# Low parts of five weight pieces: from VectorE to GpSimd, with a scaling on ScalarE

## The chip, the core and the metric

The kernel runs on one core of one Trainium2 chip. The metric is the device time of one execution in microseconds (us), the median of several runs. A core has five engines with queues of their own: TensorE (PE in the profile; its weight loads are PEld), VectorE (DVE), ScalarE (ACT), GpSimd (POOL) and SyncE (SP), which here issues the transfers. Each engine works through its queue in order and waits on semaphores that others raise.

## What is computed

A block of a transformer on 8 batches of 512 rows of 256 numbers: attention, then a mixture of experts, each with normalisation before and after and a residual sum.

```python
x = x + _layernorm(_L0_attn_ref(_layernorm(x), wq, bq, wk, bk, wv, bv, wo, bo))   # 16 heads of 16, causal mask
x = x + _layernorm(_L0_ffn_ref(_layernorm(x), Ws, bs, Wg, Wu, Wd))
# in _L0_ffn_ref: 8 experts, the best 2 of a row, D = 256, F = 688
logits = xt @ Ws + bs
topk_w, topk_idx = jax.lax.top_k(logits, K)
g = jnp.einsum('td,edf->tef', xt, Wg)
u = jnp.einsum('td,edf->tef', xt, Wu)
h = jax.nn.silu(g) * u
y = jnp.einsum('tef,efd->ted', h, Wd)
```

The expert weights Wg, Wu and Wd come in float32. The kernel holds each weight, scaled by 256, as the sum of two float16 parts: the high part is the rounded value, the low part is the scaled value minus the high part.

## The kernel before

The attention is cut into 32 groups: 8 batches of 512 rows with 4 groups of 4 heads each. A group has 12 steps. In a step TensorE makes a bank of transposed scores, ScalarE takes their exponentials (L984), and for the group two further on TensorE makes the scores once more and VectorE takes their row-maxima (L1155; for the 19th group and later ones L1168). Three times in a group, after the 4th, 8th and 12th exponential, GpSimd cuts the mask's triangle out of the exponentials (`cut`, L748 to L760); TensorE multiplies by the values only after the cut. A row-maximum lets TensorE go on with the scores, so a late row-maximum on VectorE holds up TensorE, and with it ScalarE. What stands in which step is written out by hand in tables (`AT_FINISH`, `AT_SLOTS`, `EARLY_AT` and others): in a batch's second group VectorE adds a bias to the projection output `y` of the batch before (L1187), which ScalarE has just taken out of PSUM in two halves (L900), and prepares a normalisation whose power GpSimd takes (L700); at the end of the fourth group it writes the routing slots (L1276 to L1287), which GpSimd's scatter (L145) waits for.

Between all this the 24 weight pieces are split: piece n is of expert n // 3, and n % 3 tells gate (wg), down (wd) or up (wu). A piece lands in one of two stages in SBUF, by n's parity, as 128 partitions of 2 x 688 (gate, up) or 1536 (down) float32 numbers. There are two ways to split one:

- VectorE's way: ScalarE writes the high part, `high_part` (L904, its instructions on L911); VectorE then makes the low part in two halves, `low_half` (L1361), each one instruction that scales the stage and subtracts the high part (L1368 down, L1370 gate and up, where a half is one instruction of 640 and one of 48 columns).
- GpSimd's way, for the pieces in `POOLED` (L508), which are four ahead of the first batch and one of each group of the first batch: ScalarE writes the high part, then scales the stage in place, `scale_stage` (L914, L917), and GpSimd subtracts, `low_part` (L741, L745), down in one instruction and gate and up in two.

The next piece for the same stage is loaded by SyncE (`load_piece`, L542) once the low part is made. Each group of the second and third batch splits one piece (n = 12 to 19), as does the fourth batch's first group; the fifth batch's first group splits two and its second group the last one (n = 23). `HIGH_AT` and `LOW_AT` (L510, L511) give the step of the high part and the two steps of the low halves in each of a batch's four groups. Behind the last piece, VectorE and ScalarE wait until all low parts of both engines are done (L1394, L938). From the 19th group on, expert tiles are woven into the groups, and behind the last group the remaining tiles run with TensorE as the fullest engine.

Of the kernel before, what the change touches and what calls it, by code (L numbers as in the profile page):

```python
# [14 lines left out]
B, T, D = 8, 512, 256  # L15
# [3 lines left out]
G, J = 4, 4  # L19
# [131 lines left out]
def program(nc, sb, sem, spare, bank, keep, x, wq, wk, wv, wo, bq, bk, bv, bo, ws, bs, wg, wu, wd,  # L151
# [5 lines left out]
    with stack:  # L157
# [338 lines left out]
        def misc(key):  # L496
# [5 lines left out]
        EARLY = 4  # L502
# [2 lines left out]
        LAST_PIECES = len(PIECES_OF) - 1  # L505
        PIECES_AT = {(grp // G, grp % G): tuple(range(EARLY + sum(PIECES_OF[:grp]), EARLY + sum(PIECES_OF[:grp + 1])))
                     for grp in range(G * B)}
        POOLED = tuple(range(EARLY)) + tuple(PIECES_AT[0, g][0] for g in range(G))  # L508
        LOW_RANK = [sum((m in POOLED) == (n in POOLED) for m in range(n)) for n in range(PIECES)]
        HIGH_AT = (6, 0, 5, 6)  # L510
        LOW_AT = ((8, 9), (2, 3), (7, 8), (8, 9))  # L511
# [24 lines left out]
        with nc.Block() as block:  # L536
# [158 lines left out]
            def _(pool):  # L695
# [45 lines left out]
                def low_part(n):  # L741

                    pool.wait_ge(scaled_ready, LOW_RANK[n] + 1)
                    for (dst, src), (high, _) in zip(places(n, 1), places(n, 0)):
                        last = gp.tensor_tensor(dst, src, high, ALU.subtract)  # L745
                    last.then_inc(pool_low, 1)
# [43 lines left out]
                def batch(b):  # L790
                    first, in_last, scattering = b == 0, b == B - 1, b >= 2
                    for g in range(G):
                        if scattering and g == 0:
                            pool.wait_ge(slot_ready, b - 1)
                            pool.wait_ge(copy_ready, b - 1)
                        if scattering and (g, None) in AT_SCATTER:
                            scatter_rows(gp, keep, xs_dram, AT_SCATTER.index((g, None)), len(AT_SCATTER))
                        for c in range(CUTS):
                            at = (g, c)
                            if at == (0, 0) and not in_last:  # L800
                                rsqrt(1 if first else 3 * b - 1)
                            if at == (1, 1) and not first:
                                rsqrt(3 * b - (1 if in_last else 0))
                            if at == (2, 0) and not first:
                                rsqrt(3 * b + 1 - (1 if in_last else 0))
                            cut(G * b + g, c)
                            n = G * b + g - FIRST_TILE
                            if n >= 0:
                                tile_low(n, c)
                            if n >= 1 and c == 0:  # L810
                                store_tile(n - 1)
                            if n >= -1 and c == 1:
                                take_tile(n + 1)
                            if first and c == 0:
                                low_part(PIECES_AT[b, g][0])
                            if at in AT_SCATTER and scattering:
                                scatter_rows(gp, keep, xs_dram, AT_SCATTER.index(at), len(AT_SCATTER))

# [47 lines left out]
            def _(act):  # L866
# [110 lines left out]
                def batch(b, first, in_last):  # L977
                    for g in range(G):
                        grp = G * b + g
                        for i, (j, tiles) in enumerate(FILLS):  # L980
                            lo, hi = P_COL[tiles[0], j], P_COL[tiles[0], j] + width(tiles)
                            act.wait_ge(st_mm, NF * grp + i + 1)
                            act.wait_ge(pv_mm, NF * grp + i + 1)
                            sc.activation(pT[:, lo:hi], ST_BANK[i % 2][:, 0:hi - lo], ACT.Exp,  # L984
                                          scale=1.0 / INV_SCALE).then_inc(p_ready, 1)
                            n = grp - FIRST_TILE
                            if n >= 1 and i == 0:
                                tile_high(n - 1, 3)
                            if n >= 0 and i in (4, 8, 10):
                                tile_high(n, (4, 8, 10).index(i))  # L990
                            if n >= 0 and i in AT_UP:
                                tanh(n, AT_UP[i])
                            for what, of in EVICT_AT.get(NF * grp + i, ()):
                                evict(what, of)
                            if n >= 1 and i == 5:
                                take_tile_y(n - 1)
                            if -1 <= n and i == AT_TILE_T:
                                take_tile_xT(n + 1)
                            if (g, i) == (3, 2) and not first:
                                copy_rows(b - 1)  # L1000
                            if (g, i) == (3, 5) and not first:
                                weight(b - 1)
                            if first and i in (3, 7):
                                high_part(PIECES_AT[b, g][i // 4])
                            if first and i == 4:
                                scale_stage(PIECES_AT[b, g][0])
                            if not first and i == HIGH_AT[g]:
                                for n in PIECES_AT[b, g]:
                                    high_part(n)

                evict("xnT", 0)
                for g in range(G - 1):
# [83 lines left out]
            def _(dve):  # L1096
# [278 lines left out]
                def batch(b, first, in_last):  # L1375
                    for g in range(G):
                        grp = G * b + g
                        ahead = grp + 2 <= LAST
                        if ahead:
                            wait_filled(dve, ("max", grp))  # L1380
                        n = grp - FIRST_TILE
                        for i in range(NF):
                            if n >= 0 and i % 2:
                                gate(n, i // 2)
                                product(n, i // 2)
                            if ahead:
                                maxima(grp + 2, (g + 2) % G, i)
                            if i in ((10, 11) if first else LOW_AT[g]):
                                for m in PIECES_AT[b, g][1:] if first else PIECES_AT[b, g]:
                                    low_half(m, i - (10 if first else LOW_AT[g][0]))  # L1390
                            if n >= 1 and i == 1:
                                tile_last_low(n - 1)
                            if (grp, i) == (LAST_PIECES, 7):
                                dve.wait_ge(pool_low, len(POOLED))  # L1394
                                dve.wait_ge(dve_low, PIECES - len(POOLED))
                                v.memset(h1[P // 4:P // 2, CP - 1, TS:2 * TS], 0.0).then_inc(rows_cleared, 1)
                            if i == AT_TAKE_ATT and not (first and g == 0):
                                if g == 1 and not first:
                                    wait_filled(dve, ("attT", b - 1))
                                take_att(grp - 1, (g - 1) % G)  # L1400
                            for k, at in enumerate(AT_NEXT_NORM):
                                if at == (g, i) and not in_last:
                                    next_norm(b + 1, 1 if first else 3 * b - 1, k)
                            for k, at in enumerate(AT_FINISH):
                                if at == (g, i) and not first:
                                    finish(b - 1, 3 * b - (1 if in_last else 0), k)
                            for k, at in enumerate(AT_PLAN):
                                if at == (g, i) and b >= FIRST_PLAN:
                                    plan(b - FIRST_PLAN, k)
                            for k, at in enumerate(AT_ROUTE):  # L1410
                                if at == (g, i) and not first:
                                    route(b - 1, k)
                            for k, at in enumerate(AT_SLOTS):
                                if at == (g, i) and not first:
                                    slots(b - 1, k)
                            for what, of in EVICT_AT.get(NF * grp + i - 1, ()):
                                if what == "v":
                                    bias_v(of)
# [572 lines left out]
```

## Time and profile before

| what | before |
|---|---|
| median of 3 runs | 864.89 us (864.86 to 867.05) |
| the profiled execution, its whole time | 864.17 us |
| its span, first to last instruction | 862.4 us |
| busy: TensorE, VectorE, ScalarE, GpSimd | 710.9, 624.7, 547.2, 406.9 us |
| the first batch's groups | 35 to 92 us of the span |
| second and third batch | 92 to 148, 148 to 207 us |
| fifth batch's second group | 284 to 301 us |
| tiles behind the last group | from 575 us on |

A row of a timeline gives the start from the span's beginning, how long it took, engine, line, operation, names as out<-in, shapes, how many instructions are merged in it, and in brackets the idle time of the engine just before it with what ended it. A row without a bracket had no idle time ahead that counts. The rows by form give the busy time of all instructions of one shape, the mean of one in nanoseconds, and the idle time ahead of them.

### The profile page before, as it was taken

What the parts mean: (1) busy time and instruction counts of PE and PEld (TensorE: products, weight loads), DVE (VectorE), ACT (ScalarE), POOL (GpSimd) and SP (SyncE); (2) the same over time, 40 slices, a digit from 0 to 9 for tenths busy, and PEclk for the clock granted to TensorE, in tenths of its full rate; (3) what the DMA queues carried; (4) which work ended last, traced back from release to release, by engine and by line L of the source; (5) the groups of instructions that cost most, each with busy time, mean ns of one, the idle gap of its engine ahead of it and who ended that gap; (6) DMA issues with size and microseconds to landing.
All of it is one profiled execution on the core that took longest, in us unless ns stands there. A gap on an engine that the chain in (4) does not pass through costs nothing. (4 is left out here: it accounts for less than half of the span.)

```text
span 862.4 us, 21755 instructions
## 1 busy us (share of the span) xinstructions
PE 710.9 (82%) x6822; PEld 471.1 (55%) x6822; DVE 624.7 (72%) x2042; ACT 547.2 (63%) x1117; POOL 406.9 (47%) x475
## 2 busy tenths in 40 slices
PE   3677777768787889899999998988979999999930
PEld 1254444444443355555555555557757888888820
DVE  6877898898787988898879889565645445445438
ACT  4688776857666567676667776665635555555537
POOL 2643322443334335654656566656563343343327
PEclk9979998988896599999989999999999999999975
DMA  6434332445350111211112121212346333333249
GB/s 198 141 100 147 95 101 57 141 139 165 123 184 13 59 45 27 44 37 34 27 33 50 22 38 32 57 26 52 56 103 139 45 43 45 45 44 45 39 107 307
DMA packets 74009, 69.10 MB, mean 80 GB/s; under 512 B 6832, under 2 KB 67888, under 8 KB 73904
## 3 DMA queue, kind: packets, MB, share of 16 engines
q1 hardware_dynamic: 60624, 53.23, 20.4%
q0 software_dynamic: 13280, 14.49, 12.0%
q8 instruction: 63, 1.03, 0.5%
q14 instruction: 42, 0.34, 0.1%
HBM read 34.04 MB, written 31.29 MB: 76 GB/s over the span
## 5 line engine op out<-in xcount | busy, mean ns | idle before, releaser
L984 ACT ACTIVATE pT<-bank 128x512 f16<-128x512 f32 (+1 forms) x384 | 199.9, 535 | 101.8 <-PE bank L1646 99.2
L758 POOL TENSOR_SCALAR_AFFINE_SELECT pT<-pT 128x512 f16<-128x512 f16 x128 | 90.8, 773 | 142.6 <-ACT pT L984 142.4
L1155 DVE TENSOR_REDUCE nmax<-bank 128x1 f16<-128x384 f32 (+2 forms) x216 | 126.0, 600 | 29.0 <-PE bank L1635 27.2
L1895 PE MATMUL bank<-tile_xT,gu_part 128*128 128x256 f16 (+1 forms) x1100 | 133.3, 277 | 7.1 <-DVE stage L1455 6.5
L1895 PEld LDWEIGHTS bank<-tile_xT,gu_part 128*128 (+1 forms) x1100 | 107.2, 100 | 30.8 <-issue 9.0
L1455 DVE SCALAR_TENSOR_TENSOR stage<-bank,stage 128x512 f32<-128x512 f32 (+1 forms) x100 | 55.5, 555 | 79.4 <-ACT stage L1037 66.5
L1168 DVE CUSTOM_DVE_ANT_0 unused<-bank,mask 128x384 f16<-128x384 f32 (+2 forms) x224 | 103.0, 485 | 9.9 <-PE bank L1624 8.9
L784 POOL DMA_INDIRECT expert_rows<-tile_y,tile_dest x52 | 83.5, 1606 | 53.3 <-ACT tile_y L969 44.0
L1917 PE MATMUL bank<-wd_part,stage 128*128 (+2 forms) x850 | 103.2, 273 | 4.1 <-ACT stage L1046 2.7
L1739 PE MATMUL bank<-tile_xT,gu_part 128*128 128x256 f16 (+1 forms) x616 | 86.4, 279 | 13.2 <-DVE stage L1352 12.9
L1046 ACT ACTIVATE stage<-stage 128x512 f16<-128x512 f32 (+1 forms) x100 | 52.4, 524 | 58.9 <-DVE stage L1455 55.1
L1917 PEld LDWEIGHTS bank<-wd_part,stage 128*128 128x128 f16 (+2 forms) x850 | 76.4, 97 | 24.4 <-issue 16.0
L1462 DVE TENSOR_TENSOR stage<-stage 128x512 f16<-128x512 f32 (+1 forms) x100 | 55.8, 558 | 37.4 <-ACT stage L1046 35.2
L1677 PEld LDWEIGHTS bank<-va,pT 128*128 128x128 f16 x1280 | 56.1, 99 | 44.9 <-issue 27.7
L145 POOL DMA_INDIRECT dispatch_rows<-rows,slot x64 | 65.9, 1030 | 27.7 <-issue 15.2
L1677 PE MATMUL bank<-va,pT 128*128 128x17 f16 x1280 | 68.3, 174 | 9.7 <-POOL pT L758 9.5
L1739 PEld LDWEIGHTS bank<-tile_xT,gu_part 128*128 (+1 forms) x616 | 57.0, 101 | 28.9 <-issue 18.7
L1646 PE MATMUL bank<-qT,kT 32*128 32x512 f16 (+3 forms) x256 | 71.6, 321 | 0.4
L1757 PE MATMUL bank<-wd_part,stage 128*128 (+2 forms) x476 | 68.8, 277 | 0.0
L1624 PE MATMUL bank<-kT,qT 32*128 32x384 f16 (+2 forms) x224 | 63.2, 323 | 5.0 <-DVE nmax L1168 4.7
L1037 ACT ACTIVATE stage<-bank 128x512 f32<-128x512 f32 (+1 forms) x100 | 45.4, 478 | 28.8 <-PE bank L1895 28.1
L700 POOL TENSOR_TENSOR std<-veps,power 128x4 f16<-128x4 f16 x24 | 26.1, 1088 | 79.0 <-DVE veps L1126 79.0
(201 smaller groups left out, 1421.3 us busy)
## 6 DMA issues: line engine op xcount, KB each, us to landing
expert_rows<-tile_in SPq DMA_DIRECT2D x8, 1024.0 KB, 6.8
stage<-wg SPq DMA_DIRECT2D x8, 688.0 KB
stage<-wu SPq DMA_DIRECT2D x8, 688.0 KB
stage<-wd SPq DMA_DIRECT2D x8, 640.0 KB
tile_in<-dispatch_rows SPq DMA_DIRECT2D x39, 130.0 KB
gu_part<-expert_rows SPq DMA_DIRECT2D x16, 256.0 KB, 5.6
out<-gu_part SPq DMA_DIRECT2D x16, 256.0 KB, 2.5
x_sb<-x SPq DMA_DIRECT2D x8, 256.0 KB
```

The source lines that it names most:

```text
L145: gp.indirect_dma_start(out=xs_dram[:, :], in_=keep["rows"][:, t, r, :], in_offset=None, out_offset=bass.IndirectOffsetOnAxis(ap=keep["slo ...
L758: last = gp.affine_select(out=diagonal, in_=diagonal, compare_op=ALU.is_ge, fill=0.0, base=0, pattern=[[0, J], [1, P]], channel_multiplier=-1)
L784: gp.indirect_dma_start(out=ys_dram[:, :], in_=y_of(n)[:, t, :], in_offset=None, out_offset=bass.IndirectOffsetOnAxis(ap=dest[n % 2][:, t: ...
L984: sc.activation(pT[:, lo:hi], ST_BANK[i % 2][:, 0:hi - lo], ACT.Exp, scale=1.0 / INV_SCALE).then_inc(p_ready, 1)
L1155: v.tensor_reduce(columns, S_BANK[i % 2][:, 0:n * len(heads)].rearrange("p (j n) -> p j n", n=n), AX.X, ALU.max, negate=True).then_inc(s_m ...
L1168: last = v.tensor_tensor_reduce(out=unused[:, i % 2, at:at + n], in0=S_BANK[i % 2][:, at:at + n], in1=mask[:, T - n:T], scale=-1.0, scalar ...
L1646: last = mm(ST_BANK[i % 2][:, at:at + n], keys[rows, P * kt:P * (kt + 1)], qT[rows, g, P * kt:T], start=True, stop=True)
L1677: last = mm(OUT[:, qt, j, 0:HD + 1], pT[:, at:at + P], va[:, g, kt, j, :], start=(i == 0 and qt == 0), stop=(i == NF - 1 and qt == QT - 1))
L1739: last = mm(target, keep["gu"][part][:, bass.ds(col + (k * GU + at), width_)], tile_xT[n % 2][:, k, :], start=(s == 0), stop=(s == 2 * KD ...
L1757: last = mm(Y_BANK[:, D * t:D * (t + 1)], h[0:rows, c // 2, at:at + P], keep["wd"][w][0:rows, bass.ds(col + c * D, D)], start=(c == 0 and ...
L1895: last = mm(target, keep["gu"][part][:, bass.ds(col + (kd * GU + at), width_)], tile_xT[(WOVEN + m) % 2][:, kd, :], start=(s == 0), stop=( ...
L1917: last = mm(Y_BANK[:, D * t:D * (t + 1)], h[0:rows, c // 2, at:at + P], keep["wd"][w][0:rows, bass.ds(col + c * D, D)], start=(c == 0 and ...
```

## The change

In every batch but the first, the pieces of the second and the fourth group go GpSimd's way. These are five pieces, and they are called places A to E here:

| place | batch, group | piece n | kind |
|---|---|---|---|
| A | second, second | 13 | down |
| B | second, fourth | 15 | gate |
| C | third, second | 17 | up |
| D | third, fourth | 19 | down |
| E | fifth, second | 23 | up |

(The fourth batch's second and fourth group and the later groups have no piece.) ScalarE scales the stage in the step after the high part. GpSimd subtracts behind the first cut of a second group and behind the last cut of a fourth group. VectorE's two halves of these pieces go away.

```diff
--- before.py
+++ after.py
@@ -505,7 +505,9 @@
         LAST_PIECES = len(PIECES_OF) - 1
         PIECES_AT = {(grp // G, grp % G): tuple(range(EARLY + sum(PIECES_OF[:grp]), EARLY + sum(PIECES_OF[:grp + 1])))
                      for grp in range(G * B)}
-        POOLED = tuple(range(EARLY)) + tuple(PIECES_AT[0, g][0] for g in range(G))
+        POOL_GROUPS = (1, 3)
+        POOLED = (tuple(range(EARLY)) + tuple(PIECES_AT[0, g][0] for g in range(G))
+                  + tuple(n for b in range(1, B) for g in POOL_GROUPS for n in PIECES_AT[b, g]))
         LOW_RANK = [sum((m in POOLED) == (n in POOLED) for m in range(n)) for n in range(PIECES)]
         HIGH_AT = (6, 0, 5, 6)
         LOW_AT = ((8, 9), (2, 3), (7, 8), (8, 9))
@@ -813,6 +815,9 @@
                                 take_tile(n + 1)
                             if first and c == 0:
                                 low_part(PIECES_AT[b, g][0])
+                            if not first and at in ((1, 0), (3, 2)):
+                                for piece in PIECES_AT[b, g]:
+                                    low_part(piece)
                             if at in AT_SCATTER and scattering:
                                 scatter_rows(gp, keep, xs_dram, AT_SCATTER.index(at), len(AT_SCATTER))
 
@@ -1007,6 +1012,9 @@
                             if not first and i == HIGH_AT[g]:
                                 for n in PIECES_AT[b, g]:
                                     high_part(n)
+                            if not first and g in POOL_GROUPS and i == HIGH_AT[g] + 1:
+                                for n in PIECES_AT[b, g]:
+                                    scale_stage(n)
 
                 evict("xnT", 0)
                 for g in range(G - 1):
@@ -1386,7 +1394,7 @@
                             if ahead:
                                 maxima(grp + 2, (g + 2) % G, i)
                             if i in ((10, 11) if first else LOW_AT[g]):
-                                for m in PIECES_AT[b, g][1:] if first else PIECES_AT[b, g]:
+                                for m in PIECES_AT[b, g][1:] if first else () if g in POOL_GROUPS else PIECES_AT[b, g]:
                                     low_half(m, i - (10 if first else LOW_AT[g][0]))
                             if n >= 1 and i == 1:
                                 tile_last_low(n - 1)
```

ScalarE in place A, from the eviction of xnT at the end of the group before, before the change (L984 exponentials, L911 high part, L900 halves of y, L887 and L890 q and k):

```order
L883 ACTIVATE xnT<-bank 128x1024
L984 ACTIVATE pT<-bank 128x512
L911 ACTIVATE wd_part<-stage 128x1536
L984 ACTIVATE pT<-bank 128x512
L900 ACTIVATE y<-bank 128x512
L984 ACTIVATE pT<-bank 128x512 x2
L887 ACTIVATE qT<-bank,bq_sb 128x512
L900 ACTIVATE y<-bank 128x512
L984 ACTIVATE pT<-bank 128x512 x2
```

The same stretch of ScalarE after the change, whose lines are numbered a little higher (L989 is L984, L916 is L911, L905 is L900; L922 is the scaling):

```order
L888 ACTIVATE xnT<-bank 128x1024
L989 ACTIVATE pT<-bank 128x512
L916 ACTIVATE wd_part<-stage 128x1536
L989 ACTIVATE pT<-bank 128x512
L905 ACTIVATE y<-bank 128x512
L922 ACTIVATE stage<-stage 128x1536
L989 ACTIVATE pT<-bank 128x512 x2
L892 ACTIVATE qT<-bank,bq_sb 128x512
L905 ACTIVATE y<-bank 128x512
L989 ACTIVATE pT<-bank 128x512 x2
```

The scaling of the stage stands between the second and the third exponential, ahead of the second half of y.

GpSimd before the change, from place A's first cut (the last of the five in the first row) to the scatter at the third batch's beginning, behind place B (L758 cuts, L700 powers, L145 scatter):

```order
L758 AFFINE_SELECT pT<-pT 128x4x128 x5
L700 TENSOR_TENSOR std<-veps,power 128x4
L758 AFFINE_SELECT pT<-pT 128x4x128 x3
L700 TENSOR_TENSOR std<-veps,power 128x4
L758 AFFINE_SELECT pT<-pT 128x4x128 x8
L145 DMA dispatch_rows<-rows,slot 36864x130 x2
```

GpSimd in the same stretch after the change (L747 is `low_part`):

```order
L760 AFFINE_SELECT pT<-pT 128x4x128 x5
L747 TENSOR_TENSOR wd_part<-stage,wd_part 128x1536
L702 TENSOR_TENSOR std<-veps,power 128x4
L760 AFFINE_SELECT pT<-pT 128x4x128 x3
L702 TENSOR_TENSOR std<-veps,power 128x4
L760 AFFINE_SELECT pT<-pT 128x4x128 x8
L747 TENSOR_TENSOR gu_part<-stage,gu_part 128x2x640
L747 TENSOR_TENSOR gu_part<-stage,gu_part 128x2x48
L145 DMA dispatch_rows<-rows,slot 36864x130 x2
```

One subtraction stands between place A's first cut and the power, two between place B's last cut and the scatter.

VectorE in place A before the change, from the third row-maximum on (L1155 row-maxima, L1368 halves of the low part, L1180 attention output, L1187 bias add to y):

```order
L1155 TENSOR_REDUCE nmax<-bank 128x1 x3
L1368 SCALAR_TENSOR_TENSOR wd_part<-stage,wd_part 128x768
L1155 TENSOR_REDUCE nmax<-bank 128x1
L1368 SCALAR_TENSOR_TENSOR wd_part<-stage,wd_part 128x768
L1155 TENSOR_REDUCE nmax<-bank 128x1
L1179 RECIPROCAL rden<-bank 128x16
L1180 TENSOR_TENSOR att<-bank,rden 128x4x64
L1187 TENSOR_TENSOR y<-y,bo_sb 128x1024
```

VectorE there after the change:

```order
L1163 TENSOR_REDUCE nmax<-bank 128x1 x5
L1187 RECIPROCAL rden<-bank 128x16
L1188 TENSOR_TENSOR att<-bank,rden 128x4x64
L1195 TENSOR_TENSOR y<-y,bo_sb 128x1024
L1163 TENSOR_REDUCE nmax<-bank 128x1
L1124 BN_STATS stats<-y 128x6 x2
L1163 TENSOR_REDUCE nmax<-bank 128x1
```

The two halves are gone, and the bias add stands behind five row-maxima and the attention output of the group before.

## Rows read from the trace of the kernel before

**Rows 1.** Sums over places A to E: span, then busy time (and instructions) of each engine.

```profile
sum 70.96, PE 56.83 PEld 31.16 DVE 62.10 ACT 49.79 POOL 19.85; mean PE 11.37 PEld 6.23 DVE 12.42 ACT 9.96 POOL 3.97
```

**Rows 2.** Groups by form: the low halves, the scalings, GpSimd's subtractions, all places of the kernel.

```profile
L1370 DVE SCALAR_TENSOR_TENSOR gu_part<-stage,gu_part 128x640 f16<-128x640 f32 x22 | 19.8, 901 | 0.1
...
L745 POOL TENSOR_TENSOR gu_part<-stage,gu_part 128x1280 f16<-128x1280 f32 x5 | 13.1, 2613 | 20.7 <-ACT stage L917 20.7
...
L1368 DVE SCALAR_TENSOR_TENSOR wd_part<-stage,wd_part 128x768 f16<-128x768 f32 x10 | 9.6, 959 | 0.0
...
L745 POOL TENSOR_TENSOR wd_part<-stage,wd_part 128x1536 f16<-128x1536 f32 x3 | 9.3, 3096 | 7.2 <-ACT stage L917 7.2
...
L1370 DVE SCALAR_TENSOR_TENSOR gu_part<-stage,gu_part 128x48 f16<-128x48 f32 x22 | 7.9, 357 | 0.0
...
L917 ACT ACTIVATE stage<-stage 128x1376 f32<-128x1376 f32 x5 | 6.8, 1353 | 0.1
...
L917 ACT ACTIVATE stage<-stage 128x1536 f32<-128x1536 f32 x3 | 4.4, 1483 | 0.0
...
L745 POOL TENSOR_TENSOR gu_part<-stage,gu_part 128x96 f16<-128x96 f32 x5 | 1.8, 366 | 0.0
```

**Rows 3.** Timeline of ScalarE, place A.

```profile
109.24 1.11 ACT L984 ACTIVATE pT<-bank 128x512 f16<-128x512 f32 x2
...
110.76 0.65 ACT L900 ACTIVATE y<-bank 128x512 f16<-128x512 f32 x1
```

**Rows 4.** Timeline of VectorE, place A.

```profile
109.58 0.56 DVE L1155 TENSOR_REDUCE nmax<-bank 128x1 f16<-128x384 f32 x1 [0.17 <-PE bank L1635]
...
110.92 0.69 DVE L1155 TENSOR_REDUCE nmax<-bank 128x1 f16<-128x512 f32 x1
...
112.26 0.68 DVE L1187 TENSOR_TENSOR y<-y,bo_sb 128x1024 f16<-128x1024 f16 x1
```

**Rows 5.** Timeline of GpSimd, place A.

```profile
110.41 1.09 POOL L758 TENSOR_SCALAR_AFFINE_SELECT pT<-pT 128x512 f16<-128x512 f16 x1 [4.38 <-ACT pT L984]
...
116.73 1.01 POOL L700 TENSOR_TENSOR std<-veps,power 128x4 f16<-128x4 f16 x1 [5.23 <-DVE veps L1126]
```

**Rows 6.** Timeline of VectorE and GpSimd where they meet.

```profile
40.71 0.60 DVE L1136 TENSOR_SCALAR xn<-x_sb,mean,rstd 128x256 f16<-128x256 f16 x2
...
43.94 3.10 POOL L745 TENSOR_TENSOR wd_part<-stage,wd_part 128x1536 f16<-128x1536 f32 x1 [4.05 <-ACT stage L917]
...
44.33 3.37 DVE L1136 TENSOR_SCALAR xn<-x_sb,mean,rstd 128x256 f16<-128x256 f16 x2
...
439.13 1.16 POOL L774 TENSOR_TENSOR stage<-stage 128x512 f16<-128x512 f32 x1 [1.17 <-ACT stage L956]
...
439.18 1.15 DVE L1313 TENSOR_TENSOR whole<-stock,iota_t 128x32 f32<-128x32 f32 x1
```

**Rows 7.** Timeline of ScalarE and VectorE, place C.

```profile
167.28 1.12 ACT L984 ACTIVATE pT<-bank 128x512 f16<-128x512 f32 x2
...
170.74 0.68 DVE L1187 TENSOR_TENSOR y<-y,bo_sb 128x1024 f16<-128x1024 f16 x1
```

**Rows 8.** Timeline of ScalarE and VectorE, place E.

```profile
289.93 0.60 ACT L984 ACTIVATE pT<-bank 128x512 f16<-128x512 f32 x1 [0.53 <-PE bank L1646]
...
293.03 0.68 DVE L1187 TENSOR_TENSOR y<-y,bo_sb 128x1024 f16<-128x1024 f16 x1
```

**Rows 9.** Timeline of ScalarE and VectorE, place B.

```profile
145.35 0.74 ACT L984 ACTIVATE pT<-bank 128x256 f16<-128x256 f32 x2
...
150.65 0.56 DVE L1155 TENSOR_REDUCE nmax<-bank 128x1 f16<-128x384 f32 x1
```

**Rows 10.** Timeline of ScalarE and VectorE, place D.

```profile
204.06 0.74 ACT L984 ACTIVATE pT<-bank 128x256 f16<-128x256 f32 x2
...
208.80 0.55 DVE L1155 TENSOR_REDUCE nmax<-bank 128x1 f16<-128x384 f32 x1
```

## Prediction

> **What bounds the kernel now.** I read the page first: busy times and the 40 slices. In the first third VectorE is the fullest engine and GpSimd the emptiest; the last third belongs to TensorE and has none of the changed work. So I then summed the five places of the change, A to E, over their stretches: 70.96 us in which VectorE is busy for 62.10, ScalarE for 49.79, GpSimd for 19.85 [rows 1]. Then the timeline of each place, engine by engine, asking what stands without a gap. In A, ScalarE runs without idle time through the first eight steps (none of its rows there has a bracket; two stand in [rows 3]), while VectorE there waits a little for TensorE (0.17 ahead of the fourth row-maximum), and from the fifth row-maximum on VectorE has no gap [rows 4]. GpSimd stands idle for 4.38 us ahead of the first mask cut and 5.23 us ahead of the power [rows 5]. By shares alone the move looks good: work leaves the fullest engine for the emptiest. Last I looked for VectorE instructions that take longer beside GpSimd than elsewhere; that view decides.
>
> **VectorE loses.** Six halves of a gate or up piece, each 0.901 + 0.357, and four halves of a down piece of 0.959 [rows 2]: 7.55 + 3.84 = 11.4 us.
>
> **ScalarE gains** three scalings of 1.353 and two of 1.483, in all 7.0 us [rows 2]; neighbours on ScalarE overlap by about 0.12 (two exponentials of about 0.61 take 1.11 [rows 3]), so one scaling pushes what follows by 1.25 or 1.36.
>
> **GpSimd gains** 3 x (2.613 + 0.366) + 2 x 3.096 = 15.1 us [rows 2], in pieces of about 3 us, where VectorE's were under 1 us.
>
> **What a long GpSimd subtraction does to VectorE.** In the first batch GpSimd's subtraction of a down piece ran from 43.94 to 47.04. A pair of VectorE normalisations that had taken 0.60 us at 40.71 began again at 44.33, inside it, and took 3.37, or 2.77 more; the subtraction still had 2.71 to go. And a small two-input comparison of VectorE, 128x32 elements, began at 439.18, just behind a GpSimd subtraction that started at 439.13 and lasted 1.16: it took 1.15 [rows 6]. VectorE stood each time until GpSimd was through. So it matters what VectorE has in its queue when the subtraction runs.
>
> The Trainium skill ("SBUF — State Buffer", section "Who interferes with whom") puts this as a lock: an instruction of VectorE with two inputs in SBUF, or in a two-port mode, and one of GpSimd that reads SBUF exclude each other, the later one waiting for the whole of the other, while a reduction never does. By it the bias add named below is caught (two SBUF inputs), and the sum is the one I make; without it the sum would be that of the rival "no lock". The rows agree for a normalisation and a small comparison; none shows it for the bias add.
>
> **Place A.** The fourth exponential ends at 110.35 [rows 3]; the scaling stands ahead of the third, ScalarE has no gap: 111.71. The first cut follows 0.06 later [rows 5]; with VectorE's half gone from beside it I give it 0.6 of its 1.09. The subtraction runs from 112.4 to 115.5. VectorE's next instruction with two SBUF inputs is the bias add to the projection output, at 112.26 before, ended at 112.94 [rows 4]. It cannot start earlier than its operand, whose eviction ended at 111.41 [rows 3] and now ends at 112.77: inside the subtraction, whatever VectorE saves ahead of it. It streams from 115.5 and ends at about 116.1. VectorE has no gap behind it, so the place is late by 116.1 - 112.94 = 3.15. The saved 1.9 us lie ahead of this wait and are lost in it. Queued behind the add are the row-maximum TensorE needs for its next scores, and the statistics whose power GpSimd takes at 116.73: all move with it. The power itself is not held up by the subtraction, which fits in the 5.23 us [rows 5].
>
> **Place C.** Fourth exponential 168.40 + 1.25 = 169.65; cut to 170.3; subtraction of 1280 columns to 172.9, of 96 to 173.3. The bias add ended at 171.42 [rows 7]; now it ends at 173.5 to 173.9, as it slips between the two or not. Late by 2.3.
>
> **Place E.** Here the fourth exponential waited 0.53 for TensorE, which takes up part of the scaling [rows 8]: it ends at 290.53 + 0.72 = 291.25, the cut at 291.9, the subtractions at 294.5 and 294.9. The add ended at 293.71; now at about 295.3. Late by 1.6.
>
> **Place B.** The subtraction stands behind the last cut, which needs the twelfth exponential. The tenth and eleventh end at 146.09 and move to 147.34, the twelfth follows them [rows 9]; cut to 148.5, subtraction 148.5 to 151.5. VectorE, rid of 2.5 us but now waiting for exponentials that ScalarE has pushed, reaches the casts and copies that close the routing slots, ahead of the row-maximum at 150.65 [rows 9], at 148.8 to 149.0, within the subtraction. They wait to 151.6, and that row-maximum begins at 151.9. Late by 1.25.
>
> **Place D.** The same with a down piece: exponentials 204.80 + 1.36 = 206.16, cut to 207.4, subtraction to 210.5; the row-maximum that began at 208.80 [rows 10] begins at 210.85. Late by 2.05. The scatter that GpSimd issues next waits for those slots and for the subtraction alike and moves with them.
>
> **What is hidden.** Piece loads leave SyncE 3 to 5 us later, since they wait for the subtraction; the pieces are used one or two groups on, over 12 us away, so I cost that at nothing. If that cover were gone, ScalarE would wait for a landing.
>
> **Sum.** 3.15 + 1.25 + 2.3 + 2.05 + 1.6 = 10.35 us, carried to the end, since each group waits for the one before. The profiled execution took 864.17 us: 874.5. It lies 0.72 under the median 864.89, so I say 875.2. The bounds of the unknown: all the subtractions and scalings uncovered would be 15.1 + 7.0, or 887; all of VectorE's relief and nothing else would be 864.9 - 11.4 = 853.5. Between ends so far apart I take the working by places, as rows 6 price the wait directly.
>
> **Rivals.** *Missed by tenths* (chance 0.15): in B and D the closing casts get in ahead of the subtraction. For it: the margin is 0.3 to 0.5 us. Against it: the cut ahead also holds VectorE up. Then B gains 1.25 and D 0.8: 3.15 + 2.3 + 1.6 - 2.05 = 5.0, so 869.9. *No lock* (0.07): the bias add runs beside GpSimd as a row-maximum does. ScalarE's push costs 1.05 in A (1.36 less the waiting that VectorE has anyway) and 0.5 in C; E is even; B and D give 2.05 back: -0.5, so 864.4. Against it: rows 6. *Relief passes through* (0.13), the other side: VectorE's 11.4 us leave the path, because TensorE waits for row-maxima in these groups, and the subtractions fall beside row-maxima only: 853.5, or 859 with half of it lost. It decides at the bias add: that add must be through before the cut ends. Against it: its operand is ready 1.06 us after the exponential that frees the cut (111.41 against 110.35), and cut and wait take 0.67. *All uncovered* (0.08): ops behind the add are caught again, each subtraction stops VectorE for its whole length: 15.1 us and ScalarE's pushes in part, 3 to 4: 883.
>
> **Chances.** Forecast 0.57. A measurement of this kernel tells some 0.3%, or 2.6 us, from no change. Faster: the passing relief, 0.13. Same: "no lock" and the lower edge of "missed by tenths", 0.07 + 0.02. Slower: the rest, 0.78. Eight in ten reaches from 864, which takes in "no lock", to 881, short of "all uncovered"; the forecast's own range, with each place off by up to half a microsecond or so and TensorE's clock unlike, is 871 to 879.
>
> **What would show it.** The bias add in A, C and E at 2.5 us or more instead of 0.68, ending just behind GpSimd's subtraction; a cast or copy at the end of B and D of 2 to 3 us; places A, C longer by 3.15 and 2.3 us; row-maxima unchanged; everything behind E of the same length as before. Wrong it is if the add stays at 0.68, or if the power or the cuts of GpSimd are what TensorE waits for.

## The result: 1.3% slower, and the profile after

| what | before | after |
|---|---|---|
| median of 10 runs each | 867.65 us (864.86 to 869.96) | 878.67 us (874.86 to 881.97) |
| ratio, with its 95% interval | | 1.0128 (1.0101 to 1.0155) |
| the profiled execution | 864.17 us | 878.07 us |

The change costs 11.0 us by the medians; by the interval, 8.8 to 13.4. The forecast was 875.2, within a range of 864 to 881. Of the 3.5 us between forecast and median, 2.8 lie in the reference (the three runs before gave 864.89, these ten 867.65) and 0.7 in the difference, which the sum put at 10.35. A ratio, here and below, is of the fast runs alone, so it need not equal the quotient of the two medians.

The head of the page after, span, busy time of each engine and TensorE's granted clock in 40 slices:

```profile
span 876.3 us, 21752 instructions
PE 716.0 (82%) x6822; PEld 472.7 (54%) x6822; DVE 626.4 (71%) x2026; ACT 554.0 (63%) x1122; POOL 420.6 (48%) x483
PEclk9988999988797569999999998999999999999975
```

VectorE has 16 instructions fewer, as it should, yet is busy for 1.7 us more. The stretches of the five places together, as in [rows 1]:

```profile
sum 78.06, PE 59.51 PEld 32.68 DVE 59.97 ACT 56.08 POOL 27.06; mean PE 11.90 PEld 6.54 DVE 11.99 ACT 11.22 POOL 5.41
```

The five groups last 78.06 us instead of 70.96. VectorE lost 11.4 us of halves and is down by only 2.1 there: something else on it grew. The groups by form, to be read against [rows 2]:

```profile
L747 POOL TENSOR_TENSOR wd_part<-stage,wd_part 128x1536 f16<-128x1536 f32 x5 | 15.5, 3094 | 6.8 <-ACT stage L922 6.8
...
L1195 DVE TENSOR_TENSOR y<-y,bo_sb 128x1024 f16<-128x1024 f16 x8 | 10.7, 1343 | 1.1 <-ACT y L905 1.1
...
L1290 DVE CAST slot<-slotf 128x8 uint32<-128x8 f32 x8 | 6.2, 771 | 1.2
```

GpSimd's down subtraction takes 3094 ns, as before. But the mean of the bias add (0.68 before) is 1343 over its eight, and a cast of 128x8 elements has 771. Five instructions make these means; the timelines show them. Place A (start, duration, engine, line, operation, shapes, idle time ahead in brackets), where [rows 3 to 5] stood:

```profile
108.74 1.50 ACT L922 ACTIVATE stage<-stage 128x1536 f32<-128x1536 f32 x1
...
110.11 1.10 ACT L989 ACTIVATE pT<-bank 128x512 f16<-128x512 f32 x2
...
111.28 0.64 POOL L760 TENSOR_SCALAR_AFFINE_SELECT pT<-pT 128x512 f16<-128x512 f16 x1 [5.75 <-ACT pT L989]
...
111.88 3.09 POOL L747 TENSOR_TENSOR wd_part<-stage,wd_part 128x1536 f16<-128x1536 f32 x1
...
112.83 2.70 DVE L1195 TENSOR_TENSOR y<-y,bo_sb 128x1024 f16<-128x1024 f16 x1
...
115.45 0.68 DVE L1163 TENSOR_REDUCE nmax<-bank 128x1 f16<-128x512 f32 x1
...
116.19 0.46 PE L1641 MATMUL bank<-tile_xT,qT 128*128 128x512 f16 x1 [2.27 <-DVE nmax L1163]
...
117.43 0.38 ACT L989 ACTIVATE pT<-bank 128x256 f16<-128x256 f32 x1 [2.35 <-PE bank L1654]
...
119.31 1.01 POOL L702 TENSOR_TENSOR std<-veps,power 128x4 f16<-128x4 f16 x1 [4.33 <-DVE veps L1134]
```

The add becomes VectorE's next instruction at 112.83, inside GpSimd's subtraction (111.88 to 114.97), and ends at 115.53, 0.56 behind it: it stands until GpSimd is through and then streams. The row-maximum queued behind it starts at 115.45. TensorE's scores wait 2.27 us for that row-maximum (0.55 before the change), and ScalarE's next exponential waits 2.35 us for TensorE (0.20 before). GpSimd's power comes after 4.33 us of idle time: it waits for VectorE, not for the subtraction.

The same add in places C and E, where the subtraction is two instructions, merged in its row [rows 7, 8]:

```profile
173.35 3.38 POOL L747 TENSOR_TENSOR gu_part<-stage,gu_part 128x1280 f16<-128x1280 f32 x2
...
174.28 2.22 DVE L1195 TENSOR_TENSOR y<-y,bo_sb 128x1024 f16<-128x1024 f16 x1
...
300.00 3.38 POOL L747 TENSOR_TENSOR gu_part<-stage,gu_part 128x1280 f16<-128x1280 f32 x2
...
300.76 2.40 DVE L1195 TENSOR_TENSOR y<-y,bo_sb 128x1024 f16<-128x1024 f16 x1
```

And the end of the fourth groups, B and then D [rows 9, 10]:

```profile
150.72 2.93 POOL L747 TENSOR_TENSOR gu_part<-stage,gu_part 128x1280 f16<-128x1280 f32 x2
...
151.09 2.25 DVE L1290 CAST slot<-slotf 128x8 uint32<-128x8 f32 x1
...
153.66 0.55 DVE L1163 TENSOR_REDUCE nmax<-bank 128x1 f16<-128x384 f32 x1
...
154.26 0.50 PE L1641 MATMUL bank<-wd_part,qT 128*128 128x384 f16 x1 [2.79 <-DVE nmax L1163]
...
155.87 0.60 ACT L989 ACTIVATE pT<-bank 128x512 f16<-128x512 f32 x1 [3.76 <-PE bank L1654]
...
213.42 3.09 POOL L747 TENSOR_TENSOR wd_part<-stage,wd_part 128x1536 f16<-128x1536 f32 x1
...
213.80 2.73 DVE L1290 CAST slot<-slotf 128x8 uint32<-128x8 f32 x1
...
216.67 0.55 DVE L1163 TENSOR_REDUCE nmax<-bank 128x1 f16<-128x384 f32 x1
```

Here it is the first of the closing casts that stands: eight elements of a partition, 0.17 us before, 2.25 and 2.73 now. In B the row-maximum behind it is late, TensorE waits 2.79 us for it, and ScalarE stands 3.76 us in one go, where before three waits ahead of the same exponentials came to 2.84. The exponential thus comes 5.72 us after its group's first one instead of 4.63.

### The profile page after: what moved, and what is told of

Its sections match the earlier page's. It is cut to its first block and busy times, and to the rows that moved or that the text cites. A ratio compares the mean times of both kernels' runs of the same rounds, so it can differ in the third digit from the quotient of the medians.

```text
span 876.3 us, 21752 instructions
## 1 busy us (share of the span) xinstructions
PE 716.0 (82%) x6822; PEld 472.7 (54%) x6822; DVE 626.4 (71%) x2026; ACT 554.0 (63%) x1122; POOL 420.6 (48%) x483
## 5 line engine op out<-in xcount | busy, mean ns | idle before, releaser
L989 ACT ACTIVATE pT<-bank 128x512 f16<-128x512 f32 (+1 forms) x384 | 199.5, 534 | 105.9 <-PE bank L1654 101.9
L760 POOL TENSOR_SCALAR_AFFINE_SELECT pT<-pT 128x512 f16<-128x512 f16 x128 | 88.8, 761 | 152.6 <-ACT pT L989 152.3
L145 POOL DMA_INDIRECT dispatch_rows<-rows,slot x64 | 65.3, 1020 | 24.2 <-issue 15.2
```

Of the source, the lines that this page charges most:

```text
L145: gp.indirect_dma_start(out=xs_dram[:, :], in_=keep["rows"][:, t, r, :], in_offset=None, out_offset=bass.IndirectOffsetOnAxis(ap=keep["slo ...
L760: last = gp.affine_select(out=diagonal, in_=diagonal, compare_op=ALU.is_ge, fill=0.0, base=0, pattern=[[0, J], [1, P]], channel_multiplier=-1)
```

## The experiments

**The theory.** VectorE's add (A, C, E) and first closing cast (B, D) stand until a GpSimd subtraction is through, and ScalarE's scaling pushes the exponentials; nothing else costs. **The rivals:** the added work costs wherever it stands (the subtraction by its length, the scaling by its 1.4 us); or the loss comes from the clock or from places aggravating each other.

The lengths are read in each run's own profile: from a group's first exponential to the next group's, for B and D the fourth group with the one behind it, where the late row-maximum falls. Difference to the kernel before, in us:

| kernel | A | B | C | D | E | sum |
|---|---|---|---|---|---|---|
| the change | +3.1 | +0.8 | +2.5 | +3.2 | +1.2 | +10.8 |
| second groups only (A, C, E) | +3.1 | -0.2 | +2.5 | +1.2 | +1.4 | +8.0 |
| fourth groups only (B, D) | +0.6 | +1.1 | -0.1 | +3.6 | 0.0 | +5.2 |
| a corner subtracted (A to D) | +1.6 | -1.4 | +1.0 | +0.1 | 0.0 | +1.2 |
| zeros written (A to D) | +1.6 | -1.5 | +0.8 | +0.1 | 0.0 | +1.0 |
| scaling alone | +2.8 | +0.6 | +2.1 | +1.4 | +0.6 | +7.6 |
| subtraction in quarters | +2.3 | -1.4 | +1.4 | +1.2 | +0.3 | +3.8 |

Places that a kernel left alone show how far such a length wanders by itself: -0.2 to +0.8 in A, B, C and E, +1.2 and +1.7 in D. (The last kernel below shortens the groups ahead of B and D; there they are 1.0 and 0.6 shorter.)

The clock doesn't make the difference in A and C. TensorE's granted clock fell in A from 1.00 to 0.90 and in C from 0.99 to 0.91, but with zeros written it was 0.90 and 0.89 there too, and the places lasted 15.23 and 14.97 us instead of 16.70 and 16.67. In E it was 0.50 in every kernel. In D it may have a share: after the change it was 0.82, and at 0.82 a kernel that left D alone ("behind the add") took 1.7 us more than before. Microseconds of a whole run are given below by its ratio to the kernel before.

### A corner subtracted

```diff
                     for (dst, src), (high, _) in zip(places(n, 1), places(n, 0)):
+                        if n > PIECES_AT[0, G - 1][-1]:
+                            dst, src, high = [v[:, 0:16] if n % 3 == 1 else v[:, :, 0:16] for v in (dst, src, high)]
                         last = gp.tensor_tensor(dst, src, high, ALU.subtract)
...
+                                for dst, _ in places(PIECES_AT[(1, 1, 2, 2)[g], (1, 3, 1, 3)[g]][0], 1):
+                                    gp.memset(dst, 0.0)
```

> The change in places A to D, but GpSimd subtracts 16 columns of a piece (of each half, for gate and up) in place of all; the rest of these four low parts is left out and is zero, set by GpSimd in the first batch. Place E goes VectorE's way. ScalarE's scalings stay. Theory (VectorE waits at SBUF for the long subtraction): the bias add of A and C takes 0.68 us again instead of 2.70 and 2.22, the last cast of B and D 0.17 instead of 2.25 and 2.74; A is late by about 1.05 and C by 0.5 from the scaling, B and D gain 1.25 and 0.8; in all within 1.5 us of the kernel before. Rival (ScalarE's scaling pushes the exponentials and that is the loss): A and C stay late by 2.5 to 3 us each and the kernel by 7 us or more.

Measured: 871.69 us against 868.45, ratio 1.0042 (1.0006 to 1.0077): 3.6 us late, more than the 1.5 us that the theory allowed, which the interval still takes in (0.5 to 6.7). The profile says where. The bias adds are back at their time, and so are the closing casts of B and D (0.17):

```profile
L1199 DVE TENSOR_TENSOR y<-y,bo_sb 128x1024 f16<-128x1024 f16 x4 | 2.7, 682 | 0.0
```

A to D cost 1.2 us together, as against 9.6 with the whole subtraction. Most of the rest looks like the experiment's own: in this kernel, which writes its zeros in the first batch, that batch's second and third group were 1.55 and 1.33 us longer. The next kernel does without those writes, and there the two groups were 0.29 and 0.00 longer.

### Zeros written instead

```diff
-                        last = gp.tensor_tensor(dst, src, high, ALU.subtract)
+                        if n > PIECES_AT[0, G - 1][-1]:
+                            last = gp.memset(dst, 0.0)
+                        else:
+                            last = gp.tensor_tensor(dst, src, high, ALU.subtract)
+                    if n > PIECES_AT[0, G - 1][-1]:
+                        gp.memset(y_sb[:, :, :], 0.0)
+                        last = gp.memset(unused[:, :, :], 0.0)
```

> The change in places A to D, but where GpSimd subtracted it now fills the low part with zeros and two unused tiles behind it: some 2.5 us of instructions that write SBUF and read nothing. The low parts of these four pieces are left out. Place E goes VectorE's way. 
Measured: 866.56 us, ratio 0.9996 (0.9965 to 1.0028). Place A of this kernel:

```profile
111.73 1.38 POOL L748 MEMSET wd_part<- 128x1536 f16 x1
...
112.70 0.68 DVE L1201 TENSOR_TENSOR y<-y,bo_sb 128x1024 f16<-128x1024 f16 x1
...
113.05 0.53 POOL L752 MEMSET tile_y<- 128x512 f32 x1
...
113.51 0.95 POOL L753 MEMSET unused<- 128x1024 f16 x1
```

GpSimd is busy from 111.73 to 114.46, nearly as long as with the subtraction and at the same point, and the add runs through it in 0.68. So what holds up the add is not that GpSimd is busy, nor that it writes to SBUF, but that it reads from it. What is left at A and C, 1.6 and 0.8, I put down to ScalarE's push.

The closing casts behave otherwise. Place D of this kernel:

```profile
208.17 1.38 POOL L748 MEMSET wd_part<- 128x1536 f16 x1
...
208.57 2.36 DVE L1296 CAST slot<-slotf 128x8 uint32<-128x8 f32 x1
...
209.95 0.96 POOL L753 MEMSET unused<- 128x1024 f16 x1
```

The first cast stood here as well, 2.36 us in D, to the end of the last of three fillings (210.91), and 0.90 in B; up to 1.6 had been allowed. For the cast it is thus enough that GpSimd writes. Still B and D cost no more than with the corner, where the cast took 0.17. In D the row-maximum behind the cast ended 1.1 us later than before, counted from the fourth group's start, against 2.1 with the subtraction; by the sixth exponential of the group behind, this kernel and the one with the corner stand alike (5.95 and 5.92 us after that group's first). So the price of the stand in A to D is read from the corner, which has none: 9.6 - 1.2, about 8.4 us, of which D's wandering may be 1 or more.

### Scaling alone

```diff
+        SCALED = tuple(n for b in range(1, B) for g in (1, 3) for n in PIECES_AT[b, g])
...
+                            if not first and g in (1, 3) and i == HIGH_AT[g] + 1:
+                                for n in PIECES_AT[b, g]:
+                                    scale_stage(n)
...
+                        if n in SCALED:
+                            dve.wait_ge(scaled_ready, len(POOLED) + SCALED.index(n) + 1)
+                    factor = 1.0 if n in SCALED else WSCALE
```

> The kernel before with ScalarE's five scalings of the stage added; VectorE makes the low halves as before, by a factor of one, and GpSimd has nothing new. Theory: the scaling pushes A by 1.36, C by 1.25, E by 0.7, and in B and D VectorE's halves wait for it by up to 1.3 each: 4 to 6 us late in all, and the bias add at 0.68 throughout. Rival (ScalarE's scaling is the loss of the change): 10 us or more late.

Measured: 872.43 us, ratio 1.0039 (1.0007 to 1.0070), 3.4 us late, a little under the 4 to 6 expected. Place A:

```profile
108.39 1.50 ACT L918 ACTIVATE stage<-stage 128x1536 f32<-128x1536 f32 x1
...
110.00 0.96 DVE L1375 SCALAR_TENSOR_TENSOR wd_part<-stage,wd_part 128x768 f16<-128x768 f32 x1 [2.29 <-ACT stage L918]
...
113.63 0.68 DVE L1191 TENSOR_TENSOR y<-y,bo_sb 128x1024 f16<-128x1024 f16 x1
```

The add is at 0.68, but it comes 8.05 us after the place's first exponential (105.58), 1.15 later than with zeros written (112.70 - 105.80): VectorE's first half now waits 2.29 us for ScalarE. A to D together cost 6.9 us here and 1.0 there. That difference holds VectorE's relief and this new wait in one, and the run can't part them; it does show that the scaling by itself is not free, and that it is not the 10 us and more of the rival.

### The subtraction in quarters

```diff
-                        last = gp.tensor_tensor(dst, src, high, ALU.subtract)
+                        cuts = 1 if n <= PIECES_AT[0, G - 1][-1] or dst.shape[-1] < 100 else 4
+                        step = dst.shape[-1] // cuts
+                        for m in range(cuts):
+                            s = slice(step * m, step * (m + 1))
+                            d, a, h = [v[:, s] if n % 3 == 1 else v[:, :, s] for v in (dst, src, high)]
+                            last = gp.tensor_tensor(d, a, h, ALU.subtract)
```

> The whole change, with GpSimd's subtraction of each piece in four instructions of a quarter of the columns, some 0.75 us each. Theory (VectorE waits for one instruction of GpSimd): the bias add gets in behind the quarter that runs and takes 0.7 to 1.4 us instead of 2.2 to 2.7, the cast of B and D under 1 us; A late by 1.7, C by 1.0, B and D by nothing: 3 to 6 us late in all instead of 11. Rival (back to back instructions keep VectorE out until the last, or the loss lies in GpSimd's queue): as the change, 10 us or more.

Measured: 869.68 us, ratio 1.0027 (0.9990 to 1.0063), 2.3 us late, a little under what the theory gave. Place A:

```profile
111.28 3.97 POOL L752 TENSOR_TENSOR wd_part<-stage,wd_part 128x384 f16<-128x384 f32 x4
...
112.23 1.39 DVE L1200 TENSOR_TENSOR y<-y,bo_sb 128x1024 f16<-128x1024 f16 x1
```

The add ends at 113.62, while GpSimd still has 1.6 us to go: it waited for one quarter, got in, and the next quarter waited. All of GpSimd's work is still there, even longer (3.97 against 3.09), and the places' 10.8 us fall to 3.8. The first casts of B and D take 0.44 and 0.56.

### Second groups only, fourth groups only

```diff
-        POOL_GROUPS = (1, 3)
+        POOL_GROUPS = (1,)
...
-                            if not first and at in ((1, 0), (3, 2)):
+                            if not first and g in POOL_GROUPS and at in ((1, 0), (3, 2)):
```

(in the other kernel `POOL_GROUPS = (3,)`)

> Only places A, C and E go GpSimd's way; B and D stay VectorE's. Theory (bias add held up by the subtraction, on top of ScalarE's push): each place loses what it lost in the changed kernel, 3.1 + 2.5 + 1.2 = 6.8 us, so 5 to 9 us over the kernel before, and the groups of B and D are as before. Rival (the places aggravate each other, a late place shifts the next against GpSimd's cuts): without B and D less than half of the changed kernel's 11 us is left, under 5 us.

> Only places B and D go GpSimd's way. Theory (the casts that close the routing slots are held up, but B and D have VectorE's relief as well): 0.8 + 3.2 = 4 us over the kernel before by the changed kernel's groups, 2 to 5 allowed; the two single changes sum to the whole 11 us within 3. Rival (the relief passes through in fourth groups, and their lateness in the changed kernel was handed on from A and C): within 1.5 us of before.

Measured: second groups only 876.77 us against 870.47, ratio 1.0064 (1.0027 to 1.0101); fourth groups only 874.07, ratio 1.0024 (0.9990 to 1.0057). The means of the bias add in batches two to five of the two kernels:

```profile
L1195 DVE TENSOR_TENSOR y<-y,bo_sb 128x1024 f16<-128x1024 f16 x4 | 8.1, 2028 | 0.0
```

```profile
L1195 DVE TENSOR_TENSOR y<-y,bo_sb 128x1024 f16<-128x1024 f16 x4 | 2.7, 682 | 0.0
```

Each place costs alone what it costs in company: A, C and E 3.1, 2.5 and 1.4, B 1.1, D 3.6 with its own wandering of some 1.2. By the ratios the two make 5.6 and 2.1 us, each uncertain by 3, and with that the sum of 7.7, just outside the 3 us allowed around the whole 11.0, neither meets nor refuses it. The places refuse the rival, the medians don't.

### Behind the add

```diff
+                        if b in (1, 2) and g == 2:
+                            pool.wait_ge(x1_ready, b)
+                            for piece in PIECES_AT[b, 1]:
+                                low_part(piece)
                         for c in range(CUTS):
...
-                            if not first and g in POOL_GROUPS and i == HIGH_AT[g] + 1:
+                            if b in (1, 2) and g in POOL_GROUPS and i == 9:
```

> Places A and C keep GpSimd's way with the same two instructions on ScalarE and GpSimd, but the scaling stands at step 9 and the subtraction in the next group, behind the point where the bias add is done and where VectorE has row-maxima and statistics; the other pieces stay VectorE's. Theory (what costs is where subtraction and scaling stand, not that they are there): A and C lose nothing or gain up to 0.5 each: -1 to +1 us against before, bias add back at 0.68. Rival (the added 2.8 us of ScalarE and 5.7 us of GpSimd cost wherever they stand): A and C together stay 4 to 6 us late.

Measured: 867.90 us against 870.47, ratio 0.9973 (0.9937 to 1.0009), no change that could be told. The pieces of A and C go the same way with the same instructions, and the loss is gone. Piece 13, from its scaling on:

```profile
114.00 1.48 ACT L923 ACTIVATE stage<-stage 128x1536 f32<-128x1536 f32 x1
...
120.52 0.56 DVE L1164 TENSOR_REDUCE nmax<-bank 128x1 f16<-128x384 f32 x1
...
120.56 3.10 POOL L747 TENSOR_TENSOR wd_part<-stage,wd_part 128x1536 f16<-128x1536 f32 x1 [1.95 <-DVE y L1203]
...
121.81 0.56 DVE L1164 TENSOR_REDUCE nmax<-bank 128x1 f16<-128x384 f32 x1
```

The subtraction is as long as ever; the row-maxima beside it take 0.56. A is 0.3 us shorter than before the change, C 0.8, while the third group of batch three is 0.95 longer. The rival, 4 to 6 us wherever the work stands, falls.

### The third groups instead

```diff
-        POOL_GROUPS = (1, 3)
+        POOL_GROUPS = (2,)
...
-                            if not first and at in ((1, 0), (3, 2)):
+                            if b in (1, 2) and at == (2, 2):
...
-                            if not first and g in POOL_GROUPS and i == HIGH_AT[g] + 1:
+                            if b in (1, 2) and g in POOL_GROUPS and i == 9:
```

> The pieces of the third groups of batches two and three (14 and 18) go GpSimd's way instead of those of second and fourth groups: scaling at step 9, where ScalarE waits for TensorE 3.8 us, subtraction behind the group's last cut, where VectorE has only row-maxima. VectorE's halves there stand between row-maxima for which TensorE waits 2 us and more. Theory (GpSimd's way pays where no two-input instruction of VectorE is near and VectorE's halves hold up TensorE): third groups shorter by about 2 us each, -4 us in all, bounds -6 to -1. Rival (in every group the subtraction catches something or VectorE's relief is lost in the next wait): 0 to +5 us.

Measured: 862.65 us against 870.47, ratio 0.9905 (0.9875 to 0.9934): 8.3 us quicker than the kernel before (5.7 to 10.9), twice what was expected and beyond its bound of 6, which the interval still takes in. TensorE's two waits for row-maxima in the third group of batch two, before and then here:

```profile
127.67 0.39 PE L1633 MATMUL bank<-gu_part,qT 128*128 128x512 f16 x1 [1.12 <-DVE nmax L1155]
...
131.95 0.29 PE L1633 MATMUL bank<-gu_part,qT 128*128 128x128 f16 x2 [2.05 <-DVE nmax L1155]
```

```profile
129.62 0.39 PE L1641 MATMUL bank<-gu_part,qT 128*128 128x512 f16 x1 [0.99 <-DVE nmax L1163]
...
132.74 0.29 PE L1641 MATMUL bank<-gu_part,qT 128*128 128x128 f16 x2 [0.90 <-DVE nmax L1163]
```

The long wait halves. The timeline of this kernel there:

```profile
131.85 1.41 ACT L922 ACTIVATE stage<-stage 128x1376 f32<-128x1376 f32 x1
...
135.07 2.61 POOL L747 TENSOR_TENSOR gu_part<-stage,gu_part 128x1280 f16<-128x1280 f32 x1
...
135.09 1.02 DVE L1163 TENSOR_REDUCE nmax<-bank 128x1 f16<-128x384 f32 x2 [0.18 <-PE bank L1643]
```

The scaling falls where ScalarE had stood 3.76 us for TensorE before, and two row-maxima beside the subtraction take 1.02 together, as they do elsewhere. The third groups are 1.75 and 2.77 us shorter, which is what was expected of them. The fourth groups behind them are 1.48 and 0.58 shorter as well, at a granted clock of 1.00 and 0.95 where it had been 0.89 and 0.91; whether that is chance, or follows from TensorE's shorter waits, no run tells. From the second batch's start to the third's end the net is 5.6 us. The profiled execution as a whole was yet 1.2 us longer than that of before, as the unchanged part behind E took 567.0 us in it and 561.3 in that of before; the gain of the whole is read from the medians.

## Why the prediction was right, and where it was not

**What decides** was read rightly: the VectorE instruction that meets the subtraction, not the shares of the engines. The zeros, the quarters and the move behind the add show it three ways. The Trainium skill ("SBUF — State Buffer", section "Who interferes with whom") says that a VectorE instruction with two SBUF inputs contends with a GpSimd instruction that reads SBUF, not with one that only writes it, and that a reduction on this chip never does. The runs agree on all three: the add took 2.70 us beside a subtraction and 0.68 beside the writing of zeros, and row-maxima of 384 columns took 0.56 beside subtractions, as before. The closing cast, with a single input, stood beside both, 2.73 us beside a subtraction and 2.36 beside the writing of zeros, so leaving out GpSimd's reads doesn't free it. An instruction with one of its two inputs in PSUM, the attention output (L1188), began inside place A's subtraction at 112.48 and took its usual 0.42.

**Place A**: forecast 3.15, measured 3.09. **Place C**: 2.3 against 2.53, of which the add's lateness (176.50, less the 3.03 by which the place began late, against 171.42) is 2.05 and the rest follows behind it.

**Place E**: 1.6 against 1.24. The working left open whether the add slips in between the two subtractions, which end at 294.5 and 294.9, and with some 0.6 to stream took the middle, 295.3. It slips in: it ends at 303.16, which is 294.95 without the 8.21 by which E began late.

**Place B**: 1.25 against 0.77 in the row-maximum (153.66, less the 2.24 of lateness at the fourth group's start, against 150.65). The step that missed is "They wait to 151.6": the first cast waits for the first subtraction alone, and only the copy behind the second cast waits for the 96 columns (0.34 us instead of 0.17). Otherwise the subtraction came at 148.48 where 148.5 was worked out.

**Place D**: 2.05 against 2.16 in the row-maximum (216.67 less 5.71, against 208.80). The pair of groups is 3.2 longer; the last 1.0 stands in the later part of the group behind, and the kernel with second groups only, which leaves D alone, shows 1.2 there too. I don't count it as the change's. That the sum came within 0.7 us of the medians' difference is in part luck: E and B came out 0.4 and 0.5 lower than forecast, and C and D 0.2 and 1.1 higher.

**"No lock"** was worked out at 1.05 in A, 0.5 in C and -2.05 in B and D. The run without a stand, the corner, gives 1.6, 1.0 and -1.4: ScalarE's push was put too low and the relief too high by about half a microsecond each. That rival would have ended some 1.7 us later than it was worked out at, still near no change.

**The step that missed outright** is "everything behind E of the same length as before". From E's end to the span's end it took 561.3 us before and 565.7 after. The group behind E shows how, the same work in four kernels; first before, then after, then the kernel with zeros, then the one with the subtraction behind the add (stretch, length, busy times, granted clock, DMA share, GB/s):

```profile
301.17:321.06 19.89, 17.27 (x167) 9.73 (x167) 16.75 (x64) 12.86 (x27) 7.68 (x11) 0.91 0.17 47
```

```profile
310.63:332.88 22.25, 20.00 (x167) 10.66 (x167) 17.31 (x64) 12.86 (x28) 7.71 (x11) 0.76 0.16 42
```

```profile
302.13:322.03 19.90, 17.32 (x167) 9.70 (x167) 16.72 (x64) 12.86 (x27) 7.66 (x11) 0.91 0.18 47
```

```profile
300.32:324.63 24.31, 22.39 (x167) 11.81 (x167) 17.53 (x64) 12.84 (x28) 7.74 (x11) 0.68 0.14 39
```

The length goes with the granted clock, and not with the change: the last of these kernels leaves E as it was and has the longest group. The nine kernels other than the one before took 560.7 to 570.8 us behind E, 566.4 in the mean, with the same instructions there. So the 4.4 us are mostly the luck of one execution, that of before having been a quick one (864.17 against a median of 867.65); single profiles tell places, and only medians tell the end.

**What was hidden** stayed hidden: ScalarE's only wait for a landing in batches two to five is 2.4 us in both kernels.

## What to carry to other kernels

Before work goes to an idle GpSimd, list what VectorE has queued in that stretch: beside a GpSimd subtraction, reductions ran at full speed here, while an add of two SBUF operands and even a cast of eight elements stood to its end. Beside GpSimd's writing the add ran at full speed too, the cast didn't. Where the stretch can't be changed, cut the GpSimd work in pieces, so that VectorE gets in between; better, put it where VectorE has reductions only and where VectorE's own share holds up TensorE, as in the third groups, where two pieces gave 1%, while five in the second and fourth groups cost 1.3%.

## What was not expected of the hardware

- Between two queued GpSimd subtractions a standing VectorE instruction gets in first: the pair of subtractions took 3.38 us in C and E, where the add streamed between them, and 2.93 in B, where a cast of eight elements did. Between GpSimd's fillings with zeros it didn't always: in D a cast stood through all three of them.
- GpSimd's writing of zeros, 2.7 us of it, did not lengthen VectorE's bias add at all (0.68), but a cast of eight elements stood 2.36 us beside it.
- TensorE's stretches at the lower of its two clock levels move from execution to execution: the group behind E, with the same work in it, ran at a mean granted clock of 0.91, 0.76 or 0.68 and took 19.9, 22.3 or 24.3 us.
